# Scores from stacked bfloat16 parts, a ring of four PSUM banks, new task orders and 18 unread products in a macaron block

## The chip, the cores and the metric

The kernel runs on one core of one Trainium2 chip. That core has a tensor engine (PE in the profile; its weight loads are PEld), a vector engine (DVE), a scalar engine (ACT), GpSimd (POOL) and a sync engine (SP), each with an instruction stream of its own; they meet only through semaphores. The metric is the device time of one execution in microseconds.

## What is computed

Eight sequences of 256 rows with 128 features go through three residual steps: half a feed-forward layer, attention, and half the same feed-forward layer again. The reference, cut to what matters:

```python
x = x + 0.5 * ffn(layernorm(x))         # called IN below
x = x + attention(layernorm(x))
x = x + 0.5 * ffn(layernorm(x))         # called OUT below

# ffn: 9 paths of 32 hidden features, one path chosen for each row
x_mixed = mix[0]*x[t-1] + mix[1]*x[t] + mix[2]*x[t+1]
idx = argmax(tanh(x_mixed @ Wo1 + bo1) @ Wo2 + bo2)
h = x_mixed @ W1[idx] + b1[idx];  y = h @ W2[idx] + b2[idx]
return layernorm(x + y) * gamma + beta

# attention: 16 heads, 16 features for q and k, 64 for v, causal
# features (1, x/2, x*x/(4*sqrt 2)) of q and k: their product is
w = 1 + s/4 + (s/4)**2/2                 # with s = q.k
y = (w_causal @ v) / (sum(w_causal) + 1e-12);  return y @ Wo.T
```

The kernel doesn't build the features. It uses w = ((s/4 + 1)**2 + 1)/2 and lets the factor 1/2 cancel in the quotient.

## The kernel before

All data stay on the chip between the loads at the start and the eight stores. The work is cut into small tasks, each a Python function with a sequence number n (0 to 7) and where needed a head group g (0 to 3, four heads each), a layer f (IN or OUT) or a half j. For each engine an order of its tasks is written out by hand: `front()`, then `step(k)` for k from 0 to 7, then `tail()`. `only(task, k - 1, 2)` in a step means that task for sequence k - 1 if there is one. Engines run in order, so a task that waits holds all tasks behind it.

Tasks of one sequence:

- **IN and OUT.** Statistics on DVE, scaling on POOL, `norm_in` on ACT, `transpose_in` on PE (line 252), `centre_tap` on ACT, `side_taps` on DVE, `gate_hidden` on PE (261), `tanh` on ACT, `gate_scores` on PE (269), `choose_path` on DVE (six small instructions), `path_hidden` on PE (275), `mask_hidden` on DVE (926), `transpose_hidden` on PE (282), a copy on ACT, `path_out` on PE (293), `add_paths`, `centre_out` and `scale_out` on DVE.
- **Attention, once a sequence.** `transpose_seq` (308), `project` for q and k (317), `project_v` four times (326); ACT copies q to `qs` and k twice to `ks`, each time with half its heads scaled by 0 (`pair`).
- **Attention, once a group.** `scores` (339) writes the tile S: for each head a product with 16 live features in a strip of 32 rows, so that the four heads of a group lie in four row strips of the array; each key block of 128 against 256 or 128 queries, in float32. ACT squares S into a buffer A (`square`, two instructions, line 742) and adds one to the off-diagonal block (`one_more`, 751). DVE adds one to the rest and applies the causal mask (`mask_scores`, 973). POOL adds the two key blocks (`sum_keys`, 625). PE multiplies by v (`values`, 356) and by a row of ones (`sums`, 370), both in column strips 32 wide, one per head.
- **Attention, at the end of a sequence.** ACT takes the denominators, DVE inverts them (979), POOL cuts the result into bfloat16 pieces, PE spreads them (`spread_den`, 380), DVE multiplies (`divide`, 985), PE applies Wo (`project_out`, 392), DVE adds the residual (990).

The PE has eight PSUM banks: four hold S, one the denominators (Dn), and three make the ring G. Every other PE task takes the next ring bank and waits until the task that had it three tasks earlier was copied out. S exists once, so `scores` of a group waits for both squares of the group before. A exists three times.

In `step(k)` before, attention of sequence k - 1 runs in the same step as the projections of k, the IN layer of k + 2 and k + 3 and the OUT layer of k - 3 and k - 4.

In what follows, a PE task is in *column strips* if its output goes to strips of 32 partitions (`gate_hidden`, `values`, `sums`), in *row strips* if it contracts over fewer than 65 rows (`scores`, and `gate_scores` with 64 rows), and *full* otherwise.

## Time and profile before

| | |
|---|---|
| median of 3 runs | 279.19 us |
| lowest and highest of them | 277.78 and 279.79 us |
| the profiled execution: its own time | 277.97 us |
| its span, first to last instruction | 276.2 us |
| PE busy | 251.2 us, 91% |
| DVE, ACT, POOL busy | 177.2, 164.8, 133.2 us |

The span is what the trace shows; 1.8 us of that execution lie around it. Busy PE means that at least one matmul was under way; since matmuls are pipelined, the distance from the start of one task to the start of the next is a better measure of a task's cost than its busy time.

### The profile page before, as it was taken

What the parts mean: (1) busy time and instruction counts of PE and PEld (TensorE: products, weight loads), DVE (VectorE), ACT (ScalarE), POOL (GpSimd) and SP (SyncE); (2) the same over time, 40 slices, a digit from 0 to 9 for tenths busy, and PEclk for the clock granted to TensorE, in tenths of its full rate; (3) what the DMA queues carried; (4) which work ended last, traced back from release to release, by engine and by line L of the source; (5) the groups of instructions that cost most, each with busy time, mean ns of one, the idle gap of its engine ahead of it and who ended that gap; (6) DMA issues with size and microseconds to landing.
All of it is one profiled execution on the core that took longest, in us unless ns stands there. A gap on an engine that the chain in (4) does not pass through costs nothing.

```text
span 276.2 us, 6944 instructions
## 1 busy us (share of the span) xinstructions
PE 251.2 (91%) x2710; PEld 171.6 (62%) x2710; DVE 177.2 (64%) x465; ACT 164.8 (60%) x314; POOL 133.2 (48%) x247
## 2 busy tenths in 40 slices
PE   0598879999999999999999999999999998999782
PEld 0266644756676577566766678667666854867671
DVE  2359656774767386567777559666664764787574
ACT  2333759777864985486628764878387647542310
POOL 4612677359245944173345455456374339451412
PEclk9999999999999999999999999999999999999978
DMA  7600000000000000000000000000000000000001
GB/s 240 216 0 1 4 1 0 2 2 2 0 4 2 0 2 2 0 2 1 2 21 1 4 2 19 2 2 0 21 2 1 2 21 0 4 2 0 21 19 38
DMA packets 5023, 4.63 MB, mean 17 GB/s; under 512 B 256, under 2 KB 4480, under 8 KB 4992
## 3 DMA queue, kind: packets, MB, share of 16 engines
q1 hardware_dynamic: 4416, 2.62, 3.2%
q10 hardware_dynamic: 576, 1.57, 1.5%
q8 instruction: 22, 0.36, 0.5%
q14 instruction: 9, 0.07, 0.1%
HBM read 3.14 MB, written 1.05 MB: 15 GB/s over the span
## 4 chain that ended last, share of the span: by engine, by line
PE 75%; POOL 9%; DVE 9%; issue 3%; ACT 2%; DMA 1%; POOLq 0%; DVEq 0%
PE G L356 15%; PE G L392 11%; PE G L326 9%; PE S L339 8%; PE G L293 6%; PE Dn L370 6%; PE G L275 5%; PE G L317 5%; PE G L282 4%; PE G L380 2%; POOL shift L568 2%; POOL rstd L563 2%; PE G L269 1%; PE G L252 1%; PE G L261 1%
## 5 line engine op out<-in xcount | busy, mean ns | idle before, releaser
L625 POOL TENSOR_TENSOR A<-A 128x512 f32<-128x512 f32 x32 | 41.1, 1287 | 72.2 <-ACT A L751 52.7
L742 ACT ACTIVATE A<-S 128x768 f32<-128x768 f32 x64 | 48.1, 806 | 5.3 <-PE S L339 5.3
L356 PE MATMUL G<-A,V 128*32 128x256 f32 (+1 forms) x1024 | 48.6, 328 | 0.1
L973 DVE SCALAR_TENSOR_TENSOR A<-A,causal 128x1024 f32<-128x1024 f32 x32 | 39.8, 1243 | 7.9 <-ACT A L742 7.6
L356 PEld LDWEIGHTS G<-A,V 128*32 128x32 f32 x1024 | 30.1, 110 | 22.4 <-issue 9.5
L985 DVE TENSOR_TENSOR yT<-num,G 128x1024 f32<-128x1024 f32 x16 | 19.5, 1220 | 29.1 <-PE G L380 29.1
L691 ACT ACTIVATE num<-G 128x512 f32<-128x512 f32 x32 | 19.1, 595 | 31.4 <-PE G L356 31.4
L326 PE MATMUL G<-wvT,xaT 128*128 128x512 f32 x64 | 34.0, 614 | 0.0
L392 PE MATMUL G<-woT,yT 128*128 128x128 f32 x256 | 30.6, 278 | 0.0
L339 PE MATMUL S<-qs,ks 32*128 32x128 f32 (+1 forms) x512 | 29.9, 347 | 0.6 <-ACT A L742 0.6
L392 PEld LDWEIGHTS G<-woT,yT 128*128 128x128 f32 x256 | 29.2, 192 | 0.8
L339 PEld LDWEIGHTS S<-qs,ks 32*128 32x128 f32 x512 | 23.1, 184 | 10.2 <-issue 5.7
L293 PE MATMUL G<-second,hT 99*128 99x128 f32 x192 | 26.2, 288 | 0.3 <-DVE hm L926 0.3
L293 PEld LDWEIGHTS G<-second,hT 99*128 99x128 f32 x192 | 24.4, 199 | 2.1 <-DVE hm L926 0.8
L691 ACT ACTIVATE hT<-G 99x384 f32<-99x384 f32 x32 | 15.4, 487 | 16.6 <-PE G L282 16.5
L275 PE MATMUL G<-first,xm 128*128 128x288 f32 x64 | 24.0, 459 | 0.7 <-DVE score L906 0.5
L691 ACT ACTIVATE V<-G 128x512 f32<-128x512 f32 x32 | 19.1, 597 | 6.4 <-PE G L326 6.3
L370 PE MATMUL Dn<-A,head_row 128*32 128x256 f32 x256 | 21.1, 389 | 0.6 <-POOL A L625 0.6
L926 DVE TENSOR_TENSOR hm<-G,hm 128x288 f32<-128x288 f32 x32 | 13.8, 438 | 9.6 <-PE G L275 9.3
L751 ACT ACTIVATE A<-A 128x512 f32<-128x512 f32 x32 | 20.0, 624 | 0.0
L727 ACT ACTIVATE th<-G,first 64x128 f32<-64x128 f32 x16 | 5.8, 362 | 22.8 <-PE G L261 22.8
L282 PE MATMUL G<-ident,hm 128*99 128x128 f32 x96 | 17.3, 293 | 0.9 <-DVE hm L926 0.9
(84 smaller groups left out, 375.6 us busy)
## 6 DMA issues: line engine op xcount, KB each, us to landing
out_dram<-x_out SPq DMA_DIRECT2D x8, 128.0 KB, 1.8
x_in<-in_x_dram SPq DMA_DIRECT2D x1, 640.0 KB, 9.3
second<-in_second_dram ACTq DMA_DIRECT2D x1, 589.5 KB, 4.7
woT<-in_wo_dram SPq DMA_DIRECT2D x1, 512.0 KB, 9.9
wvT<-in_wv_dram ACTq DMA_DIRECT2D x1, 512.0 KB, 8.6
x_in<-in_x_dram SPq DMA_DIRECT2D x1, 256.0 KB, 4.9
wqk<-in_wqk_dram ACTq DMA_DIRECT2D x1, 256.0 KB, 7.5
first<-in_first_dram ACTq DMA_DIRECT2D x1, 176.5 KB, 3.0
```

The source lines that it names most:

```text
L275: pe.matmul(g_[:, 0:HID], xm[f][n % NX][:, P * j:P * (j + 1)], w1, start=True, stop=True)\
L282: mm = pe.transpose(g_[0:KCH, P * c:P * (c + 1)], hm[f][n % 2][:, j, KCH * c:KCH * (c + 1)], ident[:, :])
L293: mm = pe.matmul(g_[:, D * j:D * (j + 1)], hT[f][n % 2][0:KCH, j, P * c:P * (c + 1)], w2[0:KCH, c, :], start=(c == 0), stop=(c == 2))
L326: pe.matmul(g_[:, :], xaT[n % 2][:, P * (i // 2):P * (i // 2 + 1)], wvT[:, 512 * (i % 2):512 * (i % 2) + 512], start=True, stop=True).then ...
L339: mm = pe.matmul(S[:, r, P * (1 - key):P * (3 - 2 * key)], k_[rows, P * key:P * (key + 1)], q_[rows, P * key:L], start=True, stop=True)
L356: mm = pe.matmul(g_[HALF * j:HALF * (j + 1), L * e + P * key:L * (e + 1)], V[n % NX][:, key, col:col + HALF], a[:, 1:3, j, :] if key == 0 ...
L370: mm = pe.matmul(Dn[HALF * j:HALF * (j + 1), 0:L], head_row[:, g, :], a[:, 1:4:2, j, :], start=(g == 0), stop=(g == NG - 1), skip_group_ch ...
L392: mm = pe.matmul(g_[:, D * i:D * (i + 1)], yT[:, c // 2, c % 2, P * i:P * (i + 1)], woT[:, c, :], start=(c == 0), stop=(c == 2 * NG - 1))
L625: pool.tensor_tensor(a[:, 3, :, :], a[:, 2, :, :], a[:, 0, :, :], ALU.add).then_inc(sum_ready, 1)
L691: return act.activation(out, src, ACT.Copy)
L742: act.activation(a[:, 0:3, pair_, :].rearrange("p b h q -> p h b q"), S[:, pair_, 0:3 * P].rearrange("p h (b q) -> p h b q", q=P), ACT.Squ ...
L973: dve.scalar_tensor_tensor(v, v, 1.0, wide, ALU.add, ALU.mult).then_inc(masked, 1)
```

## The change

1. **Scores.** q and k are each cut into three bfloat16 parts: ACT writes the first from PSUM (`first_part`), DVE the rest in float32 (`split_rest`), POOL the second (`second_part`), DVE the third (`third_part`). SP copies them with DMAs from SBUF to SBUF into stacks of 96 rows, 6 slots of 16 features (`restack`): slot j holds part QSLOT[j] of q and part KSLOT[j] of k, so one product over 96 rows sums the six part products. There are 12 DMAs of 128 KB for a sequence, 96 in all. `scores` is then eight bfloat16 products over 96 rows a group, four of 128 columns (diagonal) and four of 256, full tasks and each one instruction, where a float32 product takes two. `take_q` and `take_k` go.
2. **Banks.** S shrinks from four banks to three, in two separately released pieces (`s_filled[0..1]`, `squared[0..1]`); the ring G grows from three banks to four. ACT squares 512 and 1024 elements instead of twice 768.
3. **Gate scores.** `th` is padded with zeros to 128 rows, so `gate_scores` becomes a full task. Four DVE memsets at the start.
4. **Orders.** All five engines get new orders. Attention scores of k - 1 begin at the end of step k, and the rest follows in step k + 1; IN runs ahead to k + 4, OUT lags to k - 6 and k - 7.
5. **Unread products.** `keep_busy` issues 8 + 1 + 7 + 2 = 18 float32 products of the 128x128 identity into S during PE's first waits; nothing reads them.
6. **Memory.** To make room, `x_att` lies on `x_mid`, `x_out` on `x_in`, `zn` on `z`, and the inverse of `den` on `den`; a few waits are added for that (`add_paths` and `take_den`). Moments and scales get eight copies.

```diff
-NRING = 3
+QSLOT = (0, 1, 2, 0, 1, 0)
+KSLOT = (2, 1, 0, 1, 0, 0)
+NSLOT = len(QSLOT)
+STACK_COUNT = 16 * 2 * NSLOT
+NRING = 4
...
-        S = ps("S", [P, GROUP, 512])
+        S = ps("S", [P, 3, 512])
...
+            def keep_busy(count):
+
+                for _ in range(count):
+                    pe.matmul(S[:, 0, 0:P], ident[:, :], ident[:, :], start=True, stop=True)
...
             def scores(n, g):
                 if g == 0:
-                    await_drained(pe, "q", n)
-                    await_drained(pe, "k", n)
-                q_, k_ = qs[n % 2][:, g // 2, :], ks[n % 2][:, g % 2, g // 2, :]
+                    pe.wait_ge(stack_loaded[n % 2], STACK_COUNT * (n // 2 + 1))
+                at = [L * (2 * (head % 8) + head // 8) for head in range(GROUP * g, GROUP * (g + 1))]
+                q_, k_ = qs[n % 2], ks[n % 2]
                 if n or g:
-                    pe.wait_ge(squared, 2 * (NG * n + g))
-                for key in range(NT):
-                    for r in range(GROUP):
-                        rows = slice(HALF * r, HALF * (r + 1))
-                        mm = pe.matmul(S[:, r, P * (1 - key):P * (3 - 2 * key)], k_[rows, P * key:P * (key + 1)],
-                                       q_[rows, P * key:L], start=True, stop=True)
-                mm.then_inc(s_filled, 1)
+                    pe.wait_ge(squared[0], NG * n + g)
+                for h, a in enumerate(at):
+                    mm = pe.matmul(S[:, 0, P * h:P * (h + 1)], k_[:, a + P:a + L], q_[:, a + P:a + L],
+                                   start=True, stop=True)
+                mm.then_inc(s_filled[0], 1)
+                if n or g:
+                    pe.wait_ge(squared[1], NG * n + g)
+                for h, a in enumerate(at):
+                    mm = pe.matmul(S[:, 1 + h // 2, L * (h % 2):L * (h % 2 + 1)], k_[:, a:a + P], q_[:, a:a + L],
+                                   start=True, stop=True)
+                mm.then_inc(s_filled[1], 1)
...
+            def restack(n, part, i):
+                sp.wait_ge(part_ready[i][part], n + 1)
+                if n >= 2:
+                    sp.wait_ge(s_filled[0], NG * (n - 1))
+                    sp.wait_ge(s_filled[1], NG * (n - 1))
+                stack, slots = (qs[n % 2], QSLOT) if i == 0 else (ks[n % 2], KSLOT)
+                for j in range(NSLOT):
+                    if slots[j] == part:
+                        sp.dma_start(stack[j:NSLOT * FEAT:NSLOT, :].rearrange("f (r x) -> f r x", r=8),
+                                     parts[n % 2][:, i, part, :]).then_inc(stack_loaded[n % 2], 16)
...
+                pool.tensor_scalar(parts[n % 2][:, i, 1, :], rest[:, i, :], 1.0, 1.0, ALU.mult, ALU.mult)\
+                    .then_inc(part_ready[i][1], 1)
...
+                dve.tensor_tensor(rest[:, i, :], g_[:, :], parts[n % 2][:, i, 0, :], ALU.subtract)\
+                    .then_inc(done, 1)
...
+                dve.tensor_tensor(parts[n % 2][:, i, 2, :], rest[:, i, :], parts[n % 2][:, i, 1, :],
+                                  ALU.subtract).then_inc(part_ready[i][2], 1)
```

**The start of PE's program.** Names in these listings are the output tile, then what is read; `xn_0` is the normalised input, `xm_0` the mixed one, `th_0` the gate's hidden tile. Before:

```order
L252 MATMUL G<-ident,xn_0 128x128 x2
L252 MATMUL G<-ident,xn_1 128x128 x2
L300 MATMUL Dn<-second 9x128 x3
L261 MATMUL G<-xm_0,first 32x128 x2
L269 MATMUL G<-first,th_0 128x18
L275 MATMUL G<-first,xm_0 128x288
```

The same place in PE's program of the changed kernel:

```order
L256 MATMUL S<-ident 128x128 x8
L310 MATMUL Dn<-second 9x128 x3
L256 MATMUL S<-ident 128x128
L262 MATMUL G<-ident,xn_0 128x128 x2
L256 MATMUL S<-ident 128x128 x7
L271 MATMUL G<-xm_0,first 32x128 x2
L256 MATMUL S<-ident 128x128 x2
L280 MATMUL G<-first,th_0 128x18
L285 MATMUL G<-first,xm_0 128x288
```

The transpose of sequence 1 no longer stands ahead of the gate of sequence 0, and the unread products (L256) fill the places where PE waited.

**One stretch of attention on PE.** Here the buffer numbers are printed. Before, in the part of a step with the group's values (L356, four rows of the listing for a group), sums (L370) and scores (L339):

```order
L356 MATMUL G0<-A0,V2 32x256 x4
L356 MATMUL G0<-A0,V2 32x128 x4
L356 MATMUL G0<-A0,V2 32x256 x4
L356 MATMUL G0<-A0,V2 32x128 x4
L380 MATMUL G1<-rden_parts,pick_row 128x256 x2
L252 MATMUL G2<-ident,xn1_0 128x128 x2
L370 MATMUL Dn<-A0,head_row 32x256 x4
L252 MATMUL G0<-ident,xn0_1 128x128 x2
L339 MATMUL S<-qs1,ks1 128x256 x4
L339 MATMUL S<-qs1,ks1 128x128 x4
L392 MATMUL G1<-woT,yT 128x128 x16
```

In the changed kernel, in PE's program, the same tasks at the start of a step (values L370, sums L384, scores L347 and L353):

```order
L336 MATMUL G0<-wvT,xaT1 128x512
L347 MATMUL S<-qs0,ks0 128x128 x4
L353 MATMUL S<-qs0,ks0 128x256 x4
L370 MATMUL G1<-A1,V1 32x256 x4
L370 MATMUL G1<-A1,V1 32x128 x4
L370 MATMUL G1<-A1,V1 32x256 x4
L370 MATMUL G1<-A1,V1 32x128 x4
L384 MATMUL Dn<-A1,head_row 32x256 x4
L370 MATMUL G2<-A2,V2 32x256 x4
L370 MATMUL G2<-A2,V2 32x128 x4
L370 MATMUL G2<-A2,V2 32x256 x4
L370 MATMUL G2<-A2,V2 32x128 x4
```

Values and sums now stand in runs (this one goes on with a sum, another group's values and its sum), and scores stand among full tasks. Over PE's whole program the kind of task (full, row strips of 32, row strips of 64, column strips) changes 204 times from one task to the next before, 32 of them behind a `scores`, and 62 times after.

**DVE ahead of its first mask.** Before, the last instructions ahead of the first `mask_scores` (L973) are these:

```order
L926 TENSOR_TENSOR hm_1<-G,hm_1 128x288
L897 SCALAR_TENSOR_TENSOR xm_1<-G,first,xm_1 128x255
L899 SCALAR_TENSOR_TENSOR xm_1<-G,first,xm_1 128x255
L926 TENSOR_TENSOR hm_1<-G,hm_1 128x288
L946 SCALAR_TENSOR_TENSOR zn_0<-z_0,z_moments_0,gamma_half 128x128 x2
L973 SCALAR_TENSOR_TENSOR A<-A,causal 128x1024
```

In the changed kernel they are these, with a `third_part` (L1158) among them:

```order
L1104 TENSOR_TENSOR z_0<-G,xn_1 128x256
L1050 BN_STATS z_stats_0<-z_0 128x6 x2
L1053 BN_AGGR z_moments_0<-z_stats_0 128x2 x2
L1094 TENSOR_TENSOR hm_1<-G,hm_1 128x288
L1158 TENSOR_TENSOR parts<-rest,parts 128x512
L1127 SCALAR_TENSOR_TENSOR x_mid<-z_1,z_rstd_1,xb_1 128x128 x2
L1144 SCALAR_TENSOR_TENSOR A<-A,causal 128x1024
```

Counted over DVE's program up to there, 96 instructions stand ahead of the first mask before, and after 157 besides the four memsets, 7 of them from `split_rest` and `third_part`.

## Rows read from the trace of the kernel before

**Rows 1.** Three stretches: length, busy us (instructions) by engine, granted clock, DMA

```profile
0.00:40.92 40.92, 26.04 (x149) 17.46 (x149) 22.40 (x97) 17.99 (x39) 20.50 (x76) 1.00 0.23 78
40.92:252.90 211.98, 209.79 (x2466) 141.22 (x2466) 140.19 (x314) 142.82 (x267) 107.06 (x159) 1.00 0.02 4
252.90:276.20 23.30, 15.40 (x100) 12.94 (x100) 14.61 (x55) 3.94 (x9) 5.67 (x12) 0.89 0.08 23
```

**Rows 2.** Timeline of PE: start us, busy us, line, out<-in, pieces

```profile
117.81 1.02 PE L326 MATMUL G<-wvT,xaT 128*128 128x512 f32 x2
118.67 1.03 PE L317 MATMUL G<-xaT,wqk 128*128 128x256 f32 x4
119.53 0.65 PE L275 MATMUL G<-first,xm 128*128 128x288 f32 x2
120.02 1.02 PE L326 MATMUL G<-wvT,xaT 128*128 128x512 f32 x2
120.88 0.49 PE L282 MATMUL G<-ident,hm 128*99 128x128 f32 x3
121.30 1.51 PE L356 MATMUL G<-A,V 128*32 128x256 f32 x32
122.74 0.57 PE L282 MATMUL G<-ident,hm 128*99 128x128 f32 x3
123.24 0.94 PE L339 MATMUL S<-qs,ks 32*128 32x256 f32 x16
124.10 0.57 PE L282 MATMUL G<-ident,hm 128*99 128x128 f32 x3
124.60 0.64 PE L370 MATMUL Dn<-A,head_row 128*32 128x256 f32 x8
125.18 0.39 PE L380 MATMUL G<-rden_parts,pick_row 128*128 128x256 bf16 x2
125.41 1.02 PE L326 MATMUL G<-wvT,xaT 128*128 128x512 f32 x2
126.36 1.51 PE L356 MATMUL G<-A,V 128*32 128x256 f32 x32
```

**Rows 3.** Groups by line and shape: busy us, mean ns, idle before

```profile
L392 PEld LDWEIGHTS G<-woT,yT 128*128 128x128 f32 x256 | 29.2, 192 | 0.8
L380 PEld LDWEIGHTS G<-rden_parts,pick_row 128*128 128x128 bf16 x32 | 1.9, 98 | 5.4 <-POOL rden_parts L634 2.8 <-issue 2.6
```

**Rows 4.** Timeline of PE at the start

```profile
7.51 0.66 PE L252 MATMUL G<-ident,xn 128*128 128x128 f32 x2 [7.51 <-ACT xn L703]
...
11.97 0.42 PE L261 MATMUL G<-xm,first 128*32 128x128 f32 x1
...
19.20 0.44 PE L252 MATMUL G<-ident,xn 128*128 128x128 f32 x2
```

**Rows 5.** Groups by shape: DVE, ACT and POOL instructions near the new ones

```profile
L985 DVE TENSOR_TENSOR yT<-num,G 128x1024 f32<-128x1024 f32 x16 | 19.5, 1220 | 29.1 <-PE G L380 29.1
L934 DVE TENSOR_TENSOR z<-G,xn 128x256 f32<-128x256 f32 x16 | 6.7, 421 | 11.9 <-PE G L293 11.9
L742 ACT ACTIVATE A<-S 128x768 f32<-128x768 f32 x64 | 48.1, 806 | 5.3 <-PE S L339 5.3
L691 ACT ACTIVATE qs<-G 128x512 f32<-128x512 f32 x8 | 4.7, 591 | 0.7 <-PE G L317 0.7
L632 POOL TENSOR_SCALAR rden_high<-rden,minus_after 128x256 bf16<-128x256 f32 x8 | 3.8, 477 | 1.6 <-DVE rden L979 1.3
```

**Rows 6.** DMA issues: KB each and us to landing; and SP's issue time

```profile
out_dram<-x_out SPq DMA_DIRECT2D x8, 128.0 KB, 1.8
0.79 1.51 SPq L522 DMA_DIRECT2D x_in<-in_x_dram  x3
```

**Rows 7.** Timeline of the last 20 us

```profile
256.81 0.42 DVE L990 TENSOR_TENSOR x_att<-G,x_mid 128x256 f32<-128x256 f32 x1 [1.00 <-PE G L392]
264.12 2.85 PE L293 MATMUL G<-second,hT 99*128 99x128 f32 x12
```

More of the change, by code:

```diff
@@ L429, in step @@
+                transpose_hidden(2, IN, 1)
+                transpose_seq(0)
+                gate_scores(3, IN)
+                path_hidden(3, IN, 0)
+                path_hidden(3, IN, 1)
+                project(0, 0)
+                transpose_hidden(3, IN, 0)
+                transpose_in(4, IN)
+                path_out(2, IN)
+            def step(k):
+                only(spread_den, k - 4, 0)
+                only(scores, k - 2, 1)
                 only(project_v, k - 1, 2)
-                only(project, k, 0)
@@ L431, in step @@
-                only(path_hidden, k - 4, OUT, 1)
+                only(transpose_hidden, k - 7, OUT, 1)
+                only(project, k, 1)
                 only(project_v, k - 1, 3)
-                only(transpose_hidden, k - 4, OUT, 0)
-                only(values, k - 2, 3)
-                only(transpose_hidden, k - 4, OUT, 1)
-                only(scores, k - 1, 2)
-                only(transpose_hidden, k + 2, IN, 1)
-                only(sums, k - 1, 0)
-                only(spread_den, k - 2, 0)
@@ L452, in step @@
-                only(transpose_in, k + 4, IN)
-                only(scores, k, 0)
-                only(project_out, k - 2)
-                only(gate_hidden, k - 3, OUT)
-                only(path_hidden, k + 3, IN, 1)
-                only(sums, k - 1, 2)
-                only(values, k - 1, 2)
-                only(project_v, k, 1)
-            def tail():
+                only(scores, k - 2, 2)
+                only(values, k - 3, 3)
+                only(sums, k - 3, 3)
+                only(values, k - 2, 0)
@@ new lines, in step @@
+                only(sums, k - 2, 0)
+                only(values, k - 2, 1)
+                only(gate_hidden, k - 6, OUT)
+                only(gate_hidden, k + 4, IN)
+                only(sums, k - 2, 1)
+                only(spread_den, k - 4, 1)
+                only(transpose_hidden, k + 3, IN, 1)
+                only(project_v, k, 0)
+                only(gate_scores, k + 4, IN)
+                only(gate_scores, k - 6, OUT)
+                only(path_hidden, k + 4, IN, 0)
+                only(path_hidden, k - 6, OUT, 0)
@@ new lines, in step @@
+                only(scores, k - 2, 3)
+                only(path_out, k - 7, OUT)
+                only(transpose_in, k - 5, OUT)
+                only(path_out, k + 3, IN)
+                only(project_v, k, 1)
+                only(path_hidden, k + 4, IN, 1)
+                only(project_out, k - 4)
+                only(path_hidden, k - 6, OUT, 1)
+                only(transpose_seq, k + 1)
+                only(scores, k - 1, 0)
+                only(values, k - 2, 2)
+                only(sums, k - 2, 2)
@@ L462, in tail @@
                 gate_scores(4, OUT)
+                values(7, 1)
+                sums(7, 1)
+                transpose_hidden(3, OUT, 1)
+                spread_den(6, 0)
                 path_hidden(4, OUT, 0)
[L464 to L472 removed]
@@ L473, in tail @@
-                spread_den(6, 0)
-                values(7, 0)
-                spread_den(6, 1)
-                scores(7, 3)
-                sums(7, 1)
+                sums(7, 2)
+                path_hidden(4, OUT, 1)
+                spread_den(6, 1)
+                sums(7, 3)
+                path_out(3, OUT)
+                project_out(6)
+                values(7, 2)
+                transpose_hidden(4, OUT, 0)
+                spread_den(7, 0)
                 transpose_in(5, OUT)
+                values(7, 3)
@@ L508, in tail @@
                 path_out(6, OUT)
-                path_hidden(7, OUT, 1)
                 transpose_hidden(7, OUT, 0)
```

613 lines of the change are left out of this document (386 added, 227 removed).

## The prediction

> **What bounds the kernel now.** I read the busy times of three stretches first [rows 1]. Between 40.92 us, where DVE starts its first mask, and 252.90 us, where PE's last `project_out` begins, PE is busy for 209.79 of 211.98 us; DVE has 140.19, ACT 142.82 and POOL 107.06. So this part is as long as PE's work, and only what makes PE's work smaller shortens it. Around it lie two parts in which PE waits: 14.9 us idle of the first 40.92 (26.04 busy) and 7.9 of the last 23.3. Then I read PE's timeline from start to start, since its matmuls overlap: a `scores` group takes 124.10 - 123.24 = 0.86 us, a `project_v` 0.86 (117.81 to 118.67), a half of `project` pairs 0.86, a `path_hidden` 0.49, a group of values 1.44 (121.30 to 122.74), sums 0.58 (124.60 to 125.18) [rows 2].
>
> **Term 1, the scores.** Removed: 32 times 0.86 us. Added: 32 times four bfloat16 products of 256 columns and four of 128. The kernel has bfloat16 products of 256 columns already: two in 125.41 - 125.18 = 0.23 us, 0.115 each [rows 2]. For 128 columns there is no row. From below half of that, 0.058; from above all of it, 0.115, if the weight load or a fixed cost sets the pace. I take 0.07, near the lower end, since only the number of columns streamed is halved and the load seems hidden: the float32 loads of a `project_out` last 192 ns on average and the bfloat16 loads 98 ns [rows 3], yet two products follow each other in 0.115, so a load's own duration is no distance. A group is then 4 x 0.115 + 4 x 0.07 = 0.74 (0.69 to 0.92), and the gain 32 x 0.12 = **3.8 us** (from 5.4 gained to 1.9 lost).
>
> Here the Trainium skill, "TensorE: Matmul & The Clock Gate", section "LDWEIGHTS (loading the stationary operand)", speaks against the change: a load takes its number of columns divided by 1.2 ns, so 107 ns for 128 columns, whatever the rows. By it eight loads in a row pace the group at about 0.85 us, and the term would be nothing; the same page's section on fast weight load says that 128 columns of a type other than float32 load faster. The row of 98 ns lies near the first rule.
>
> **Term 2, fewer changes of strip.** Between two full neighbours `project_v` takes 0.86 us, and ahead of column strips 0.95 (125.41 to 126.36). `transpose_hidden` takes 0.42 us with one such change beside it (120.88 to 121.30) and 0.50 with two (122.74 to 123.24) [rows 2]. A change costs 0.08 to 0.09 us and stands on the path, since PE never waits there. The program's order has 204 changes before and 62 after. The 32 behind a `scores` are inside the 0.86 of term 1, so 172 - 62 = 110 go, at 0.09: **9.9 us**. Bounds: 5.5, if only half a change is really saved where tasks of two kinds overlap, and 12 if row strips cost a little more than column strips.
>
> **Term 3, the start.** The first group can't run before DVE has done what stands ahead of its mask. Before, these are 96 instructions and 22.40 us of busy time in 40.92 us: DVE was idle for 18.5 us, the wait for the first load among them [rows 1]. After, 157 stand there. The 150 old kinds cost 0.233 us each by the same row, 54 more than before: 12.6 us. The seven splits have 512 columns; DVE takes 421 ns for 256 and 1220 for 1024 [rows 5], so about 0.69: 4.8 us. The mask would come 17.4 us later if DVE were idle as long as before. By then PE has done more too: by its program, ahead of the first values three more `project_v` and three more halves of `project` (0.86 each), four `path_hidden` (0.49), three `transpose_hidden` (0.42), two `path_out` (1.4 each, half of the 2.85 that one took at the slow level [rows 7]), six small tasks at 0.3, less one `sums` (0.58): 12.4 us [rows 2]. So the start loses 5.0 us, less whatever DVE's idle time shrinks. It must shrink: three or four independent sequences are in flight instead of a chain of one, and `choose_path` of sequence 0 is no longer behind PE's transposes of sequence 1. I take 18.5 to 11.5 us idle, a net gain of **2.0 us**; the bounds are a loss of 4 (idle 17.5) and a gain of 4.5 (idle 9).
>
> The unread products are part of this. PE's clock is at the lower level at the start: two transposes take 0.66 us at 7.51 us and 0.44 at 19.20 [rows 4], although the granted clock reads 1.00 in the stretch [rows 1]; so this level, 1.2 against 2.4 GHz, is seen by durations alone. The products give PE work ahead of its first transposes, so I expect the higher level some 8 us earlier. A product is two instructions of 128 columns, 0.115 each at the upper level and 0.23 at the lower. The seven ahead of `gate_hidden` cost 1.6 us or 3.2; the first transposes end at 8.17 [rows 4], so they end at 9.8 or 11.4. Before, `gate_hidden` began at 11.97 [rows 4]. They delay nothing compared with before even in the bad case, but would hold the chain 1.5 us longer than needed.
>
> **Terms at nothing.** After the last `project_out`, three OUT sequences still drain through all engines. `x_att` of sequence 7 was written at 256.81 [rows 7], 19.4 us ahead of the end. After, parts of sequence 5 stand behind that too, about 3 us more of PE work and 3.4 of DVE work: PE's idle time stays, and its work was counted. I price it at 0, between a gain of 2 (in this stretch the granted clock averages 0.89 [rows 1] and one `path_out` took 2.85 us [rows 7]; more work might hold the clock up) and a loss of 3. DVE gains 32 instructions of 0.69, 22 us, so 199 us; POOL 16 conversions of 512, at most twice the 477 ns of 256 columns [rows 5], 15 us, so 148 (sum of rows 1: 133.2). ACT copies q and k twice in all at 0.59 instead of three times, 5 us less in all, and squares 1536 elements a group as before. All stay below 80% of the new span, and PE's work covers them. If that cover is gone in an attention-only step, ACT is next: four groups of 1.6 (squares), 0.6 and 0.6, four copies of V at 0.6 (the row of 591 ns has their width) and, estimated, 3 us of others, about 17 us, against about 20 of PE.
>
> **The transfers.** SP issued three loads in 1.51 us, 0.50 each, and a store of 128 KB landed after 1.8 us [rows 6]. Twelve for a sequence are 6 us of SP's time in a step of more than 20. In PE's order about 17 us of tasks stand between the start of a step, where the last `third_part` is, and `scores` of that sequence; behind that part only the last few transfers wait. Hidden, if a transfer costs SP less than 17 / 12 = 1.4 us. SP's `store` of sequence 0 stands ahead of the twelve for sequence 7: it waits for the end of step 7, and `scores(7, 0)` stands 18 us later.
>
> **Sum.** 276.2 - 3.8 - 9.9 - 2.0 = 260.5 us of span. With the 1.8 us around it, 262.3; the profiled execution was 1.2 us below the median of the runs, so **263.5 us**, 5.6% less.
>
> **Rivals.**
> - *A (0.62): as summed.* PE stays the bound; 263.5, own range 257 to 271.
> - *B (0.13): weight loads pace the scores.* For it: 98 ns bfloat16 loads [rows 3] against 58 ns of columns. Against it: longer float32 loads hide. A group at the upper bound 0.92 loses 1.9 instead of gaining 3.8: 269. This is the skill's rule above as a mechanism here; by the page's own figure it would be 267.
> - *C (0.15): the work is saved, and the other engines' waits take it back.* S exists once; per group ACT squares for 1.6 us (two of 806 ns [rows 5]), then DVE masks and POOL adds, and values and sums now stand close together. 0.3 us of wait in each of 32 groups is 9.6: 273. For it: DVE's added 22 us and the start, bound by DVE. Against it: a fourth ring bank, and PE's 99% in the middle with three.
> - *D (0.06), slower: the stacks come late.* If one of these transfers, 128 pieces of 1 KB from partition to partition, holds SP or its queue for 2.5 us, twelve take 30 us a sequence; above 1.4 us this sets the step: 8 x 30 + 45 + 20 = 305. No row shows such a transfer; those of rows 6 speak against it.
> - *E (0.04): the products don't raise the clock*, and term 3 turns into a loss of 2: 267.5. They then do not do what they are for.
>
> **Chances.** About 1% is what a measurement of this kernel can tell from no change, 2.8 us. A, B and E are faster, and C for the most part: 0.90. Same 0.04 (the bad end of C), slower 0.06. The range leaves out D and the extremes of A and C: 256 to 273.
>
> **What would show it.** Scores: a start-to-start distance near 0.74 for a group, loads about 98 ns and hidden (B: 0.85 to 0.92). Changes: `project_v` at 0.86 in most places, PE's work in the middle down by about 13 us with the busy share still 97% or more (C: lower, with waits on ACT or POOL). Start: two transposes in 0.44 us from about 10 us on, and DVE's first mask near 51 us. Transfers: no PE wait that ends with a DMA into `qs` or `ks`. I am wrong if the middle shows PE idle for more than 5 us, or if the mask comes after 55.

## The result and the profile after

The changed kernel takes 250.72 us (median of 4 runs, 248.53 to 251.01) against 279.26 us before; the ratio is 0.897, with a 95% interval of 0.892 to 0.902. That is 28.5 us less. 16 us had been forecast, and the time lies 5 us below the low end of the range. The profiled execution has a span of 248.9 us (before: 276.2).

Two lines of the page of the changed kernel (busy us, share of the span and instructions by engine; granted clock in 40 slices) and, from its groups by line and shape, the unread products (busy us, mean ns, idle before):

```profile
PE 234.9 (94%) x2490; PEld 175.3 (70%) x2490; DVE 202.1 (81%) x501; ACT 158.6 (64%) x306; POOL 145.1 (58%) x263
PEclk9985999999999999999999999999999999999997
L256 PE MATMUL S<-ident 128*128 128x128 f32 x36 | 8.0, 398 | 1.6 <-POOL ident L654 1.6
```

PE has 16.3 us less to do and DVE 24.9 us more. PE's idle time fell as well: from 276.2 - 251.2 = 25.0 us to 14.0. So 16.3 us of the 27.3 by which the span is shorter are work, although 8.0 us of unread products were added, and 11.0 are waits, of which these products fill 8.0. Without them PE has 24.3 us less to do and waits 3.0 us less.

The same three parts of the span as windows, cut at the first `values` and the last `project_out` (columns as in [rows 1]: length, busy us of PE, PEld, DVE, ACT, POOL, granted clock, DMA share, GB/s). First the kernel before, cut at these landmarks and not at the first mask as in [rows 1]:

```profile
0.00:48.51 48.51, 33.03 (x203) 21.28 (x203) 27.30 (x105) 25.01 (x52) 25.41 (x82) 1.00 0.19 66
48.51:252.93 204.42, 202.83 (x2410) 137.41 (x2409) 135.29 (x306) 135.81 (x253) 102.15 (x153) 1.00 0.02 4
252.93:276.20 23.27, 15.38 (x100) 12.94 (x99) 14.61 (x55) 3.94 (x9) 5.67 (x12) 0.89 0.08 23
```

The changed kernel:

```profile
0.00:58.18 58.18, 51.17 (x279) 38.02 (x279) 44.22 (x166) 30.60 (x67) 33.22 (x102) 0.94 0.30 93
58.18:226.45 168.27, 168.17 (x2100) 124.48 (x2100) 139.85 (x266) 122.72 (x228) 104.58 (x146) 1.00 0.23 66
226.45:248.90 22.45, 15.59 (x115) 12.81 (x113) 18.06 (x71) 5.27 (x12) 7.35 (x16) 0.94 0.10 30
```

The middle has no wait left on PE (0.1 us; before 1.6), in spite of DVE at 83% of it. The start is 9.7 us longer but holds 18.1 us more of PE's work, 8.0 of it unread. The end is nearly as it was.

The timeline of PE in the middle answers [rows 2] (start us, busy us, line, out<-in, pieces):

```profile
87.15 0.39 PE L347 MATMUL S<-qs,ks 96*128 96x128 bf16 x4
87.37 0.60 PE L353 MATMUL S<-qs,ks 96*128 96x256 bf16 x4
87.90 1.51 PE L370 MATMUL G<-A,V 128*32 128x256 f32 x32
89.23 0.61 PE L384 MATMUL Dn<-A,head_row 128*32 128x256 f32 x8
...
91.26 0.39 PE L347 MATMUL S<-qs,ks 96*128 96x128 bf16 x4
91.49 0.60 PE L353 MATMUL S<-qs,ks 96*128 96x256 bf16 x4
91.93 1.02 PE L336 MATMUL G<-wvT,xaT 128*128 128x512 f32 x2
```

A group of scores takes 91.93 - 91.26 = 0.67 us ahead of a full task (0.23 for the four narrow products, 0.44 for the four wide ones; the narrow four take 0.22 at 87.15; so 0.056 and 0.11 each) and 87.90 - 87.15 = 0.75 ahead of column strips. So a full task ahead of a change is longer. A strip task ahead of one is too: `values` takes 89.23 - 87.90 = 1.33 us with strips behind it, where it took 1.44 with a full task behind it [rows 2].

The weight loads of the narrow products, grouped by line and shape (busy us, mean ns, idle before):

```profile
L347 PEld LDWEIGHTS S<-qs,ks 96*128 96x128 bf16 x128 | 9.6, 98 | 7.3 <-issue 5.4 <-DMA ks<-parts 0.4
```

98 ns as in [rows 3], for products that start every 56 ns: a load's duration sets no distance. The Trainium skill, "TensorE: Matmul & The Clock Gate", section "LDWEIGHTS (loading the stationary operand)", gives 107 ns for a load of 128 columns, where this trace has 98. Eight of 107 in a row would be 0.85 us, if loads set the pace. That section doesn't say that they do, and here they don't: the group takes 0.66 to 0.67.

The new transfers, by the DMA issues (KB each, us to landing):

```profile
qs<-parts SPq DMA_DIRECT2D x48, 128.0 KB, 2.4
```

and by SP's timeline for sequence 7 (start us, us, line):

```profile
179.05 2.42 SPq L604 DMA_DIRECT2D qs<-parts  x3
181.59 3.14 SPq L604 DMA_DIRECT2D ks<-parts  x5
184.83 1.19 SPq L604 DMA_DIRECT2D qs<-parts  x2
186.13 0.55 SPq L604 DMA_DIRECT2D ks<-parts  x1
186.79 1.35 SPq L604 DMA_DIRECT2D qs<-parts  x1
```

Nine of the twelve transfers take SP 0.55 to 0.61 us each, the others 0.68, 1.06 and 1.35; it is 8.7 us for all. The last starts at 186.79 and lands 3.2 us later, at 189.9; `scores(7, 0)` starts at 192.17. The margin is 2.2 us. It is not this small everywhere: for sequences 0 to 7 the last landing is 0.0, 1.5, 7.0, 9.4, 8.2, 9.5, 11.6 and 2.2 us ahead of their first `scores`. Sequence 7 is short because SP's program has `store` of sequence 0 ahead of its twelve transfers: the first of its parts was ready at 154.4 and its stack was free at about 166, behind the last `scores` of sequence 5, but the store could be issued only at 178.54. No run tests another place for that store.

### The profile page after: what moved, and what is told of

Read it like the earlier page. It is cut to its first block, busy times and chain, and to the rows that moved or that the text cites. A ratio compares the mean times of both kernels' runs of the same rounds, so it can differ in the third digit from the quotient of the medians.

```text
span 248.9 us, 6773 instructions
## 1 busy us (share of the span) xinstructions
PE 234.9 (94%) x2490; PEld 175.3 (70%) x2490; DVE 202.1 (81%) x501; ACT 158.6 (64%) x306; POOL 145.1 (58%) x263
## 4 chain that ended last, share of the span: by engine, by line
PE 83%; DVE 9%; DMA 3%; issue 2%; SPq 1%; ACT 1%; ACTq 0%; DVEq 0%; POOL 0%; POOLq 0%
PE G L370 18%; PE G L406 12%; PE G L336 10%; PE G L303 7%; PE Dn L384 6%; PE G L327 6%; PE S L353 6%; PE G L285 5%; PE G L292 4%; PE S L347 3%; DMA second<-in_second_dram 2%; PE G L394 2%; PE S L256 2%; DMA ks<-parts 1%; PE G L262 1%
## 5 line engine op out<-in xcount | busy, mean ns | idle before, releaser
L741 POOL TENSOR_TENSOR A<-A 128x512 f32<-128x512 f32 x32 | 42.9, 1340 | 57.9 <-DVE A L1144 40.4
L370 PE MATMUL G<-A,V 128*32 128x256 f32 (+1 forms) x1024 | 48.1, 327 | 0.0
L370 PEld LDWEIGHTS G<-A,V 128*32 128x32 f32 x1024 | 30.7, 110 | 16.3 <-issue 3.1
L336 PE MATMUL G<-wvT,xaT 128*128 128x512 f32 x64 | 33.0, 596 | 0.1
L880 ACT ACTIVATE A<-S 128x1024 f32<-128x1024 f32 x32 | 32.9, 1027 | 0.0
L828 ACT ACTIVATE num<-G 128x512 f32<-128x512 f32 x32 | 18.0, 592 | 9.1 <-PE G L370 9.1
L285 PE MATMUL G<-first,xm 128*128 128x288 f32 x64 | 23.4, 451 | 0.3 <-ACT hT L828 0.2
L384 PE MATMUL Dn<-A,head_row 128*32 128x256 f32 x256 | 20.8, 382 | 0.0
L877 ACT ACTIVATE A<-S 128x512 f32<-128x512 f32 x32 | 19.0, 593 | 2.7 <-PE S L347 2.5
L1163 DVE RECIPROCAL den<-den 128x256 f32<-128x256 f32 x8 | 14.0, 1750 | 6.7 <-ACT den L902 6.7
L353 PE MATMUL S<-qs,ks 96*128 96x256 bf16 x128 | 19.2, 273 | 0.0
L292 PEld LDWEIGHTS G<-ident,hm 128*99 128x99 f32 x96 | 12.4, 169 | 8.3 <-issue 4.2
```

What stands on the lines that cost most here:

```text
L285: pe.matmul(g_[:, 0:HID], xm[f][n % NX][:, P * j:P * (j + 1)], w1, start=True, stop=True)\
L292: mm = pe.transpose(g_[0:KCH, P * c:P * (c + 1)], hm[f][n % 2][:, j, KCH * c:KCH * (c + 1)], ident[:, :])
L336: pe.matmul(g_[:, :], xaT[n % 2][:, P * (i // 2):P * (i // 2 + 1)], wvT[:, 512 * (i % 2):512 * (i % 2) + 512], start=True, stop=True).then ...
L353: mm = pe.matmul(S[:, 1 + h // 2, L * (h % 2):L * (h % 2 + 1)], k_[:, a:a + P], q_[:, a:a + L], start=True, stop=True)
L370: mm = pe.matmul(g_[HALF * j:HALF * (j + 1), L * e + P * key:L * (e + 1)], V[n % NX][:, key, col:col + HALF], a[:, 1:3, j, :] if key == 0 ...
L384: mm = pe.matmul(Dn[HALF * j:HALF * (j + 1), 0:L], head_row[:, g, :], a[:, 1:4:2, j, :], start=(g == 0), stop=(g == NG - 1), skip_group_ch ...
```

## The experiments

All ratios are to the kernel before, run on the same chip.

| kernel | median us (runs) | ratio, 95% interval |
|---|---|---|
| changed kernel, second time | 250.44 (4) | 0.892, 0.886 to 0.898 |
| changed kernel, third time | 249.76 (6) | 0.889, 0.883 to 0.895 |
| probe_full | 255.70 (4) | 0.919, 0.916 to 0.922 |
| probe_strips | 264.49 (4) | 0.948, 0.941 to 0.955 |
| gate_64_rows | 251.64 (4) | 0.904, 0.899 to 0.909 |
| before_padded_gate | 276.48 (6) | 0.989, 0.985 to 0.994 |
| old_order_short_scores | 271.60 (4) | 0.972, 0.969 to 0.975 |
| old_order_ring_four | 269.15 (4) | 0.966, 0.961 to 0.971 |
| old_scores_new_order | 281.80 (4) | 1.011, 1.006 to 1.017 |
| ring_three | 273.69 (4) | 0.978, 0.972 to 0.984 |
| ungrouped | 267.78 (6) | 0.956, 0.950 to 0.961 |
| transfers_twice | 267.80 (4) | 0.950, 0.941 to 0.958 |
| no_products | 249.71 (6) | 0.894, 0.890 to 0.898 |
| more_products | 248.23 (6) | 0.890, 0.888 to 0.892 |
| more_products_again | 248.13 (6) | 0.888, 0.883 to 0.893 |

### What a strip change costs

The mark, on the chip of the probes:

> The changed kernel once more, unedited, beside the probes on one chip: the mark for the next three. Every theory: 250.7 us, ratio 0.897 to the kernel before.

It gave 250.44 us. Then 28 identity products between full tasks:

```diff
             def project_v(n, i):
 ...
+                if not strip["before"]:
+                    probe(g_[:, 0:P])
```

> The changed kernel with 28 added float32 products of the identity (128 rows, 128 columns, nobody reads them), each placed between two tasks that work over the whole array, ahead of a project_v. No strip change is added (62 as before the edit). It is the mark for the next kernel: an identity product took 0.22 us at the upper clock, so if TensorE sets the pace all through the middle, 28 x 0.22 = 6.2 us more, 256.9 us. Rival (other engines set part of the pace, TensorE has slack): 3 us or less more.

It took 5.3 us more. Eight of the 28 products fell into the start; the 20 in the middle made it 3.9 us longer (172.19 against 168.27), and their own distances are 0.22 us each, 4.5 in all. And 28 between strips:

```diff
             def values(n, g):      # and the same in sums, into Dn[:, 3 * P:4 * P]
 ...
+                if strip["before"]:
+                    probe(g_[:, 0:P])
```

> The same 28 identity products, but each placed between two tasks in column strips (inside the runs of values and sums), so that 28 pairs of strip changes are added, 62 to 118, and nothing else differs from the kernel with the products between full tasks. Theory 1 (the price on record in the prediction, 0.09 us for each change, paid once): 56 x 0.09 = 5.0 us above that kernel, 11.3 above the changed one, 262.0 us. Theory 2 (both the task that leaves a mode and the one that enters it are lengthened, 0.31 us for a pair of changes as the distances of the two traces suggest): 28 x 0.31 = 8.7 us above that kernel, 14.9 above the changed one, 265.6 us. Theory 3 (a change costs nothing, the long distances in the kernel before were waits): the same time as that kernel.

Its output is not the reference's; that its probes in the bank of the sums spoil the denominators is the likely cause, not a shown one. It took 8.8 us more than the other (264.49 - 255.70); theory 2 had said 8.7, theory 1 5.0. That the whole times fit so closely is partly luck, since all 28 of these products lie in the middle and only 20 of the others. The timelines show the price itself. With the products between full tasks:

```profile
136.72 0.39 PE L264 MATMUL G<-ident 128*128 128x128 f32 x2
136.94 1.02 PE L355 MATMUL G<-wvT,xaT 128*128 128x512 f32 x2
```

and between strips:

```profile
127.21 0.49 PE L264 MATMUL G<-ident 128*128 128x128 f32 x2
127.63 1.51 PE L391 MATMUL G<-A,V 128*32 128x256 f32 x32
129.07 0.49 PE L264 MATMUL Dn<-ident 128*128 128x128 f32 x2
129.49 0.64 PE L408 MATMUL Dn<-A,head_row 128*32 128x256 f32 x8
130.06 0.49 PE L264 MATMUL G<-ident 128*128 128x128 f32 x2
```

and, in the changed kernel, a `sums` and a `values` with strips on both sides (L271 is `gate_hidden`):

```profile
59.51 0.61 PE L384 MATMUL Dn<-A,head_row 128*32 128x256 f32 x8
59.94 1.48 PE L370 MATMUL G<-A,V 128*32 128x256 f32 x32
61.24 0.28 PE L271 MATMUL G<-xm,first 128*32 128x128 f32 x2
```

The same product takes 0.22 us (136.94 - 136.72) there and 0.42 here (127.63 - 127.21), `values` 1.44 (129.07 - 127.63) instead of 1.30 (61.24 - 59.94), and `sums` 0.57 (130.06 - 129.49) instead of 0.43 (59.94 - 59.51). A full block between strips is 0.20 longer and a strip block between full ones 0.14, of which 0.11 come from the change behind it (by the 1.33 of above): a pair of changes costs 0.34 by these rows. The middles, cut at the same landmarks, say nearly the same: 183.28 us against 168.27 in the changed kernel. 28 products at 0.22 are 6.2 of that, the other 8.8 are 56 changes, 0.158 each or 0.31 a pair (0.17 if a product is taken at 3.9 / 20 us, as in probe_full).

The Trainium skill, "TensorEngine Tiling (Array Packing)", section "Key Properties", states that changing the tiling mode drains TensorE, without a price. The trace fits and gives one: between strips the same product is 0.49 instead of 0.39 us long and overlaps the next block by 0.07 instead of 0.17.

The 64-row products of the gate alone, put back into the changed kernel:

```diff
-                pe.matmul(g_[:, 0:PATHS * NT], th[f][n % 2][:, :], wo2, ...)
+                rows = slice(0, DM * NT)
+                pe.matmul(g_[:, 0:PATHS * NT], th[f][n % 2][rows, :], wo2[rows, :], ...)
```

> The changed kernel with gate_scores over its 64 rows again, as before the change (the padded rows are zero, so the output is the same), 16 products of 64 rows put back in the new order: 62 changes become 92, 30 of them around a full task. Theory 1 (0.09 a change): 30 x 0.09 = 2.7 us more, 253.4. Theory 2 (0.155 a change, both sides paid): 30 x 0.155 = 4.7 us more, 255.4. Theory 3 (only the 32 to 128 row or column strips cost, 64 rows nothing): 250.7.

By the medians it took 1.2 us more, by the ratios 3.4: too wide to choose by. The trace chooses: the middle is 169.93 us against 168.27 with 14 more changes there, so 0.12 a change. The timeline of this kernel:

```profile
142.72 1.02 PE L338 MATMUL G<-wvT,xaT 128*128 128x512 f32 x2
143.67 0.39 PE L281 MATMUL G<-first,th 64*128 64x18 f32 x2
144.00 0.75 PE L287 MATMUL G<-first,xm 128*128 128x288 f32 x2
144.59 0.39 PE L349 MATMUL S<-qs,ks 96*128 96x128 bf16 x4
```

and of the changed kernel at the same place:

```profile
143.00 0.29 PE L280 MATMUL G<-first,th 128*128 128x18 f32 x2
143.14 0.73 PE L285 MATMUL G<-first,xm 128*128 128x288 f32 x2
143.71 0.39 PE L347 MATMUL S<-qs,ks 96*128 96x128 bf16 x4
```

`project_v` is 0.09 longer (0.95 against 0.86), the product of the gate takes 0.33 instead of 0.14, and the block behind it 0.59 instead of 0.57. So a pair of changes between full tasks costs 0.30 here, 0.15 a change; the mean of 0.12 comes in part from the 64-row tasks that stand beside column strips, where padding takes only one change away. The same part done alone to the kernel before, by the reverse of this edit and four memsets of `th`:

> The kernel before with one part of the change alone: th padded with zero rows to 128 (four memsets on DVE at the start) and gate_scores over all 128 rows. Strip changes 204 to 179. Theory 1 (0.09 a change): 25 x 0.09 = 2.3 us less, 277.0 us. Theory 2 (0.155 a change, both sides): 3.9 us less, 275.4 us. Rival (TensorE's time is given back in other waits, since the order was set for the old durations): under 1 us less.

3.0 us less (interval 1.8 to 4.1), and its middle 202.45 us against 204.42 with 16 changes fewer: 0.12 again. (The end of its profiled execution is 1.4 us shorter too, at a granted clock of 0.99 instead of 0.89.) So on average theory 2's price for these changes was too high and theory 1's too low, although a pair between full tasks costs nearly what a pair of column strips does.

### What the scores bring in the old orders

```diff
-                for key in range(NT):
-                    for r in range(GROUP):
-                        ... k_[rows, P * key:P * (key + 1)], q_[rows, P * key:L] ...
+                for h in range(GROUP):          # S[:, 0], 128 columns
+                    ... fixed_k[:, a + P:a + L], fixed_q[:, a + P:a + L] ...
+                for h in range(GROUP):          # S[:, 1:3], 256 columns
+                    ... fixed_k[:, a:a + P], fixed_q[:, a:a + L] ...
```

> The kernel before, its orders and its ring of three kept, with the shape of the new scores alone: 4 products of 128 and 4 of 256 columns over 96 rows of bfloat16, into three banks of S and squared by ScalarE in two steps, reading two small tiles filled once with a constant, so that no parts and no transfers are needed and the output is not the reference's. ScalarE still copies q and k. Strip changes 204 to 157, products 16 to 8 a group. Theory 1 (TensorE bound, 0.09 a change): 3.8 + 47 x 0.09 = 8.0 us less, 271 us. Theory 2 (0.155 a change, a group of scores 0.02 shorter by itself): 7.3 + 0.6 = 7.9 less, 271 as well; both take TensorE's time as the time. Rival (the old order's waits on VectorE and ScalarE eat it): 276 us or more.

> The same kernel (old orders, short scores from constant tiles, output not the reference's) with the freed bank given to the ring, four instead of three. The changed kernel lost 23 us when its ring was cut to three. Theory 1 (the fourth bank is worth that only to the new order, which reuses banks sooner): within 1 us of the kernel with three, 271. Theory 2 (the ring of three holds any order back once TensorE's tasks are shorter): 5 us or more less than with three.

7.9 us less than before (271.60), as expected: TensorE's time is the time here. With a ring of four 269.15, 2.4 us less, between the two theories; but the intervals of the two overlap, and the middles are 196.12 and 195.56 us, so the old orders have little use for the fourth bank.

### What the new orders need

> The changed kernel with a ring of three PSUM banks instead of four. The fourth bank was priced at nothing in the prediction. Theory 1 (TensorE never waits for a bank, as the prediction has it): 250.7 us, within 0.5%. Rival (with TensorE tasks shorter than before, the copies out of the banks come close behind and a ring of three makes it wait): 3 to 15 us more, with idle time of PE in the middle that ends with a copy by ACT, DVE or POOL of a G bank.

The edit is `NRING = 3`. It took 273.7 us, 23 more than the changed kernel: the rival's case. The windows of this kernel:

```profile
0.00:64.62 64.62, 52.99 (x279) 38.60 (x279) 45.15 (x167) 31.72 (x69) 32.61 (x103) 0.89 0.28 84
64.62:249.58 184.96, 176.07 (x2100) 126.43 (x2099) 137.68 (x266) 123.02 (x227) 103.34 (x146) 0.98 0.21 60
```

The start is 6.4 us longer and the middle 16.7; there PE is idle for 8.9 us. The timeline shows where, with the copy that had to free the bank:

```profile
168.90 1.63 PE L336 MATMUL G<-wvT,xaT 128*128 128x512 f32 x2 [1.27 <-ACT V L828]
220.45 5.47 PE L406 MATMUL G<-woT,yT 128*128 128x128 f32 x32 [2.45 <-ACT num L828]
```

The other 7.9 us of the middle are PE's busy time, 176.07 against 168.17: `project_out` takes 5.47 us after its wait, and 3.6 otherwise, and the granted clock of the middle is 0.98 instead of 1.00. How much of the 7.9 is the clock and how much the lost overlap behind waits isn't shown.

> The changed kernel's orders on all engines, its padded gate and its 18 unread products, but the scores as before the change: float32 over four row strips of 32, three copies into qs and ks by ScalarE, no bfloat16 parts, no transfers into the stacks, four banks of S and so a ring of three. Strip changes 111 (before 204, changed kernel 62). It tells orders from scores. Theory 1 (scores 3.8 us, 0.09 a change): above the changed kernel by 3.8 + 49 x 0.09 = 8.2 us, 258.9. Theory 2 (0.155 a change, a group of scores 0.02 dearer by itself): 49 x 0.155 + 32 x 0.02 = 8.2 us above as well, 258.9, so this kernel doesn't tell the two apart but the whole from its parts: orders, gate and start would be 20 of the 28.5 us, the scores 8. Rival (the new order needs the short scores, ScalarE and the ring of three make waits in it): above 265 us.

The edit puts the old `scores`, `square`, `take_q` and `take_k` into the changed kernel and takes parts and transfers out. 281.8 us, 1.1% above the kernel before: the rival again. The orders don't pay alone, with the three ring banks that the old scores leave. The middle is 192.15 us with 10.7 idle, the start 64.32. The short scores are what frees the fourth bank, and the orders live on that bank.

Last, the same instructions in another order:

```diff
 ...
                 only(values, k - 3, 3)
+                only(project_v, k - 1, 3)
                 only(sums, k - 3, 3)
 ...
                 only(sums, k - 2, 0)
+                only(spread_den, k - 4, 1)
+                only(project_v, k, 0)
                 only(values, k - 2, 1)
+                only(transpose_hidden, k + 3, IN, 1)
                 only(gate_hidden, k - 6, OUT)
 ...
```

(and `sums(k - 2, 2)` behind two `transpose_hidden`), beside the changed kernel on that chip:

> The changed kernel once more, the mark for the next two on the same chip: 250 us, ratio 0.894.

> The changed kernel with the same instructions on TensorE in another order within each step: project_v(k - 1, 3), spread_den(k - 4, 1), project_v(k, 0) and the transposes of hidden values put between values, sums and gate_hidden, so that 18 pairs of strip changes come back, 62 changes to 98, with real tasks and not with probes. Theory 1 (0.09 a change): 36 x 0.09 = 3.2 us more, 253.5. Theory 2 (0.31 a pair): 5.6 us more, 255.9. Rival (what the orders gained was the cover of waits and not the number of changes, so no number follows from the count): under 1.5 us, or over 9 us with idle time on TensorE in the middle.

It took 18.0 us more (267.78 against 249.76), past both theories, so the rival's upper case holds. The window of its middle:

```profile
59.80:243.94 184.14, 174.97 (x2101) 122.85 (x2100) 136.11 (x266) 122.49 (x227) 102.40 (x146) 1.00 0.21 60
```

and a row of PE's timeline in it:

```profile
131.44 1.10 PE L336 MATMUL G<-wvT,xaT 128*128 128x512 f32 x2 [1.28 <-ACT num L828]
```

184.14 against 168.27 us: PE's busy time grew by 6.8 us, near the 5.6 that 36 changes cost by theory 2, and its idle time from 0.1 to 9.2. The row of the timeline is one of four such waits, 4.8 us in all: a `project_v` pulled ahead meets a bank that ACT's copy of `num` hasn't freed. So the count of changes gives the work, but an order is also a fit of bank use to the copies, and 9 us hang on that.

### Transfers

Each transfer issued twice, the copy into memory that nobody reads:

```diff
+                        sp.dma_start(spare_d[...], parts[n % 2][:, i, part, :]).then_inc(stack_loaded[n % 2], 16)
```

> The changed kernel with each of its 96 transfers of bfloat16 parts into the stacks of q and k issued twice, the second copy into memory that nobody reads, and scores waiting for all of them. The prediction hides the transfers. Theory 1 (hidden, and so also when doubled, as long as they land before scores(n, 0)): within 1 us of the changed kernel. Rival (they end close to the wait of scores): 2 us or more slower, with PE waits that end with a DMA.

By the medians 17.4 us more than the changed kernel had on another chip, by the ratios 16: the rival, and by far more than its 2 us. PE's longest wait group in the waits (us in total, times, longest):

```profile
PE S L347 <- DMA spare_dram<-parts: 13.0, 3, 6.2
```

Three sequences of eight wait: 0 for 5.6 us, 1 for 1.3 and 7 for 6.2. They are the three whose margins in the changed kernel were 0.0, 1.5 and 2.2 us; the others, with 7 us and more, stay covered even when doubled. Single transfers are hidden (0.2 us of PE's waits in the changed kernel end with one, ahead of `scores(0, 0)`), by a wide cover in the middle and a narrow one at both ends.

### The start and the products

> The changed kernel without the 18 unread identity products in TensorE's first waits, nothing else. Theory 1 (the prediction's, its rival E turned round): the clock would come up some 8 us later and the start would be 4 us longer, 254.7. Theory 2 (after the products the trace shows the granted clock at half from 17 to 24.5 us all the same, and VectorE's rows are near full in that stretch, so the start goes at VectorE's pace): 1 us or less, 250 to 252.

> The changed kernel with 10 further unread identity products: 6 after transpose_in(2, IN), where TensorE waited 1.15 us at 15.17, 2 before gate_hidden(1, IN) and 2 after transpose_hidden(0, IN, 1), where it waited 0.36 us each. They fill the waits at 14 to 17 us after which the granted clock fell to 0.5 until 24.5. Theory 1 (the lower clock costs the start): the 7.5 us at half clock would shrink to about 4, 3 us or more less, 247.5. Theory 2 (the start goes at VectorE's pace): the clock stays up and the time is the same within 1 us.

> The changed kernel with the 10 further unread products in TensorE's waits at 14 to 17 us, now beside the changed kernel itself. Its ratio was 0.890 against 0.894 for the kernel without any products. Theory 1 (the granted clock that stays up shortens the start): 1 to 2 us below the changed kernel, with the first values some 1.5 us earlier. Theory 2 (the start goes at VectorE's pace, the difference was chance): within 0.7 us of it.

The first takes `keep_busy` out, the other adds `keep_busy(6)`, `(2)` and `(2)`. Without the 18 products the time is that of the changed kernel, within the intervals. But they do bring PE to the upper level of its clock, 2.4 instead of 1.2 GHz, earlier. Two transposes of PE in the changed kernel, then the same without the products:

```profile
12.86 0.40 PE L262 MATMUL G<-ident,xn 128*128 128x128 f32 x2
```

```profile
12.56 0.63 PE L262 MATMUL G<-ident,xn 128*128 128x128 f32 x2
```

The next task starts 0.23 us later with them and 0.42 without. Still the first `values` starts at 58.18 us with them and at 55.82 without in these two executions, and at 53.91 with them in a third: the earlier clock brought no gain that shows. With 10 more, the ratios overlap as well; beside each other on one chip 0.888 (0.883 to 0.893) against 0.889 (0.883 to 0.895).

The windows 8 to 18 and 18 to 26 us show what differs. The changed kernel in the execution of its page, then the same program a third time, then with more products:

```profile
8.00:18.00 10.00, 8.13 (x49) 6.48 (x49) 8.12 (x32) 4.32 (x11) 6.18 (x17) 0.97 0.33 106
18.00:26.00 8.00, 8.00 (x39) 6.38 (x39) 5.24 (x24) 2.11 (x5) 2.26 (x6) 0.61 0.01 4
```

```profile
18.00:26.00 8.00, 5.37 (x39) 3.86 (x38) 7.51 (x34) 3.64 (x9) 3.27 (x10) 1.00 0.01 4
```

```profile
8.00:18.00 10.00, 9.53 (x76) 8.04 (x75) 8.36 (x36) 4.35 (x11) 7.54 (x20) 1.00 0.34 111
```

One program has a granted clock of 0.61 in one execution and 1.00 in another, and its first `values` at 58.18 and 53.91 us; middle and end agree (168.27 and 168.28; 22.45 and 22.41). Nearly all that this kernel varies by lies in the start, as far as its traces show. In the first execution the clock fell after PE's waits at 14.0 to 15.2 and 15.7 to 16.1 us:

```profile
15.17 0.54 PE L292 MATMUL G<-ident,hm 128*99 128x128 f32 x3 [1.15 <-DVE hm L1094]
16.08 0.41 PE L271 MATMUL G<-xm,first 128*32 128x128 f32 x4 [0.36 <-DVE xm L1067]
18.81 2.77 PE L303 MATMUL G<-second,hT 99*128 99x128 f32 x12
```

A `path_out` that takes 1.34 us elsewhere takes 2.56 (the next task starts at 21.37). More products fill these waits. That the waits alone bring the clock down isn't shown: PE waits 1.15, 0.36 and 0.36 us there, and in the third execution 0.78, 0.37 and 0.36 ahead of the same tasks, where the clock stays up. Leaving out one execution of 473.8 us, which no other execution of that kernel comes near (ungrouped had one of 475.8), the 11 executions with them spread over 246.2 to 249.1 us (median 248.2), the 14 of the changed kernel over 246.4 to 252.7 (median 250.6). The best execution is the same; whether the slow starts are rarer is likely by this but not shown, since the chips differ and the intervals overlap. It is the candidate for a version better than both, by 1 to 2 us at most.

## Why the prediction was wrong

The side was right, the bound was right (PE, 100% busy in the middle), and the mechanisms were there. The sum was 13 us short; neither of its signs of being wrong came (0.1 us idle in the middle, the mask at 54.19), since what was wrong were prices. In the profiled spans 11.6 us were missing (260.5 against 248.9), of which terms 2 and 1 account for 9.3:

- **Term 2 failed, and is the largest miss.** It priced each of 110 changes at 0.09 us, as the difference of one block with and without a strip neighbour. That is what one side pays. The block on the other side is longer too: 0.16 a change between strips of 32 and the full array (probe_strips), 0.12 for 64 rows. With 25 changes of the 64-row kind, 25 x 0.12 + 85 x 0.16 = 16.6 us instead of 9.9. The prediction compared only full tasks with each other. The side that strips pay could be read from the kernel before, where a `sums` ahead of `values` takes 0.45 us (84.74 - 84.29) and one between full tasks 0.58 [rows 2]:

```profile
84.29 0.64 PE L370 MATMUL Dn<-A,head_row 128*32 128x256 f32 x8
84.74 1.48 PE L356 MATMUL G<-A,V 128*32 128x256 f32 x32
```

- **Term 1 was mis-sized.** A group takes 0.66 us between full tasks, not 0.74: 32 x 0.20 = 6.4 instead of 3.8 us. The 128-column product starts 0.056 after the last, below the bound of 0.058 that was taken as the cheapest, and 0.07 had no row behind it. In the old orders (old_order_short_scores) the scores and the 47 changes that go with them brought 7.9 us; by the prediction's own terms, 3.8 and 47 - 32 changes at 0.09, it would have been 5.2. The expectation of that run counted the 32 twice, and hit 8.0 by that. Rival B is out.
- **Term 3 named the mask nearly right, and its gain is small.** First mask at 54.19 us in the execution of the page and 49.91 in another, where 51 was said. By the windows PE's idle time of the start fell from 15.5 to 7.0 us, and 8.0 of these 8.5 us are the unread products: 0.5 us of gain where 2.0 was said. The products did raise the clock earlier, but this gave nothing that no_products could lose, so rival E's 4 us don't exist. The clock also fell again in the start in some executions, behind waits which the 18 products don't fill.
- **The terms at nothing.** The end fell by 0.8 us, within its bounds. DVE has 202 us (199 said), POOL 145 (148), ACT 159 (160). PE's idle time in the middle went from 1.6 to 0.1 us. The fourth bank was weighed only against rival C; ring_three shows that the new orders lose 23 us without it, while the old ones gain 2.4 from it by the medians, with intervals that overlap.
- **The transfers** are hidden, and rival D is out: 0.72 us of SP's time each in sequence 7, 1.35 the longest there. The last landings of sequences 2 to 6 come 7.0 to 11.6 us ahead of their `scores`, but in sequence 7 only 13.6 us lie between the store of sequence 0 and `scores(7, 0)`, where 18 was said, and 2.2 are left behind the last landing; sequences 0 and 1 have 0.0 and 1.5.
- **Rival C did not happen** here, but it is what happens with one bank fewer (ring_three) or another order (ungrouped): 9 us of PE's idle time in each middle.

The sum in measured terms: the short scores with their changes 7.9 us (old_order_short_scores), the padded gate 3.0 (before_padded_gate), the other 132 - 62 = 70 changes at 0.16 11.2. That is 22.1 of the 24.3 us by which PE's work without the products fell. With PE's waits, 11.0 - 8.0 = 3.0, it is 25.1 of the 27.3 us of span; 2.2 us stay open. The third number is worked out from the price, since the new orders need their bank and their scores to pay; how much of the shorter waits comes from which of the engines' orders stays open.

## What to carry to other kernels

Price a change of array mode from a pair, as the block put between two of the other kind plus what its neighbours gain in length, and measure it with probes that nobody reads: here 0.31 us a pair, as much as a small task. Judge a new task order together with the number of PSUM banks that it cycles through and with whatever frees them: here the scores alone brought 7.9 of 28.5 us, the fourth bank behind them 2.4 by the medians, and the new orders gave back 23 us without that bank and all of the gain with the old scores. Look at each sequence's margin, and not at one: a transfer that is covered by 7 us in the middle can have none at the ends.

## What the runs showed of the hardware

- A change between column strips of 32 and the full array costs 0.16 us, and both neighbours pay (probe_strips); one that a 64-row block adds costs 0.12 us on average (gate_64_rows, before_padded_gate). Around a 64-row block between full tasks a pair of changes costs 0.30, of which 0.02 fall on the block behind.
- bfloat16 products of 128 columns over 96 rows, each with a weight load of its own, follow each other in 0.056 us, although each load lasts 98 ns (the changed kernel).
- The granted clock in the start isn't a property of the program: three executions of one kernel read 0.61, 0.82 and 1.00 between 18 and 26 us, and their first `values` start at 58.18, 59.42 and 53.91 us; the rest differs by less than 0.1 us (the changed kernel, the second and the third time).
